# A binarised convolution block with attention: order of the first half convolutions, place of the group sums, operand of the variance

### What does this kernel compute?

```python
def _gn(v, G=32, eps=1e-05):
    g = v.reshape(B_, G, C_ // G, H_, W_)
    m = jnp.mean(g, axis=(2, 3, 4), keepdims=True)
    s = jnp.var(g, axis=(2, 3, 4), keepdims=True)
    return ((g - m) / jnp.sqrt(s + eps)).reshape(v.shape)

# block L0, on x tiled 4 times along the channels
out = bconv3x3(xr, w1, groups=4)              # signs of x and w
out = relu(batchnorm(out, bn1))
out = bconv3x3(out, w2, groups=4)             # signs again
out = batchnorm(out, bn2) * lambdas
out = relu(out.reshape(B, 4, 64, H, W).sum(axis=1) + identity)

# block L1
m = resize(masks, (B, 1, H, H), 'bilinear')
mid = x * m
atten = concatenate([mean(mid, 1), max(mid, 1), m], axis=1)
atten = sigmoid(conv7x7(atten, conv_w))
out = mid * atten
rn = (out - mean(out)) * rsqrt(var(out) + EPS) * in_gamma + in_beta   # over H, W
out = relu(5 * rn)

x = x + L0(_gn(x))
x = x + L1(_gn(x))
```

### What was edited?

TensorE's order in a turn of the loop becomes conv1(k, 1), turn 0, turn 1, conv2(k, 0), group_2, turn 2; before it was turn 0, turn 1, conv1(k, 1), group_2, turn 2, conv2(k, 0). The group sums of the second norm go to columns 508 and 509 of small[1] for the first 14 tiles, with waits of their own: TensorE waits for the reduction of turn 0, and VectorE for turn 2, before it reads them. The mix loses its wait for the variance. The variance plus epsilon is written to PSUM beside the sums and read from there, by one fused instruction for each tile. ScalarE makes the word of tile k before the relu of tile k-2, and takes the high sums before the gates. VectorE takes the low sums before the statistics.

```diff
--- before.py
+++ after.py
@@ -114,12 +114,12 @@
         bnst = sb("bnst", [P, 3, NT, 2, 6], F32)
         mv = sb("mv", [P, 3, NT, 2], F32)
         dm = sb("dm", [P, 2, NT], F32)
-        veps = sb("veps", [P, 2, NT], F32)
+
         nm1 = sb("nm1", [P, NT], F32)
         ve1 = sb("ve1", [P, NT], F32)
         r1 = sb("r1", [P, NT], F32)
         nmr1 = sb("nmr1", [P, NT], F32)
-        dm2 = sb("dm2", [P, NT], F32)
+
         b1 = sb("b1", [P, NT], F32)
         nm2 = sb("nm2", [P, NT], F32)
         ve2 = sb("ve2", [P, NT], F32)
@@ -224,8 +224,11 @@
             at = padded[:, PW + 1:PW + 1 + (H - 1) * PW + W]
             return bass.AP(at.tensor, at.offset, [list(at.ap[0]), [PW, H], [1, W]])
 
-        def group_at(t):
-            return small[1][:, AT_GROUP:AT_GROUP + 2 * t]
+        def group_at(t, m=2):
+            return small[1][:, AT_GROUP:AT_GROUP + m * t]
+
+        def group2_at(t, m=2):
+            return y[:, 0:m] if t >= POOL_X else small[1][:, AT_GROUP + 12:AT_GROUP + 12 + m]
 
 
         x_in = [sem(f"x_in{t}") for t in range(NT)]
@@ -250,7 +253,7 @@
         steps1, steps2 = sem("steps1"), sem("steps2")
         var1, var2 = sem("var1"), sem("var2")
         rstd1, rstd2, shift2 = sem("rstd1"), sem("rstd2"), sem("shift2")
-        bias1, shift1, square1 = sem("bias1"), sem("shift1"), sem("square1")
+        bias1, shift1 = sem("bias1"), sem("shift1")
         signed = sem("signed")
         conv1_done, worded1, gated_low, gated_high = (
             sem(n) for n in ("conv1_done", "worded1", "gated_low", "gated_high"))
@@ -699,13 +702,13 @@
                                    scale=sc3[:, t:t + 1]).then_inc(relu_half, 1)
 
             for k in range(1, NT):
+                words1(k, 0)
                 relu_block(k - 2)
-                words1(k, 0)
-                high_gates(k, 0)
-                low_gates(k, 0)
                 if k == 1:
                     keep_mask_h()
                 high_sums(k - 1, 1)
+                high_gates(k, 0)
+                low_gates(k, 0)
                 sign_x(k + 1)
                 if k == 1:
                     keep_mask_w()
@@ -760,18 +763,15 @@
                     stats_of(t, 2, o[:, t, :])
 
             def group_terms(n, a, z, nm, ve, mean, chain, count, var):
-                ps = (group_at(z - a) if n == 0 else y[:, 0:2]).rearrange("p (t m) -> p m t", m=2)
+                ps = (group_at(z - a, 3) if n == 0 else group2_at(a, 3)).rearrange("p (m t) -> p m t", m=3)
                 dve.tensor_scalar(nm[:, a:z], ps[:, 0, :], -1.0, None, ALU.mult).then_inc(mean, 1)
-                dve.tensor_scalar(veps[:, n, a:z], ps[:, 1, :], EPS, None, ALU.add).then_inc(chain, 1)
+                dve.tensor_scalar(ps[:, 2, :], ps[:, 1, :], EPS, None, ALU.add).then_inc(chain, 1)
                 dve.tensor_tensor(dm[:, n, a:z], mv[:, n, a:z, 0], ps[:, 0, :], ALU.subtract).then_inc(chain, 1)
                 dve.wait_ge(chain, 2 * count)
-                if z - a == 1:
-                    dve.scalar_tensor_tensor(ve[:, a:z], dm[:, n, a:z], dm[:, n, a:z], veps[:, n, a:z],
-                                             ALU.mult, ALU.add).then_inc(var, 1)
-                    return
-                dve.tensor_tensor(dm2[:, a:z], dm[:, n, a:z], dm[:, n, a:z], ALU.mult).then_inc(square1, 1)
-                dve.wait_ge(square1, count - 3)
-                dve.tensor_tensor(ve[:, a:z], dm2[:, a:z], veps[:, n, a:z], ALU.add).then_inc(var, 1)
+                for t in range(a, z):
+                    last = dve.scalar_tensor_tensor(ve[:, t:t + 1], dm[:, n, t:t + 1], dm[:, n, t:t + 1],
+                                                    ps[:, 2, t - a:t - a + 1], ALU.mult, ALU.add)
+                last.then_inc(var, 1)
 
             def terms1(n):
                 dve.wait_ge(group1, n + 1)
@@ -780,6 +780,8 @@
             def terms2(t):
                 if has(t):
                     dve.wait_ge(group2, t + 1)
+                    if 0 < t < POOL_X:
+                        dve.wait_ge(turned, turn_count(t - 1, 2))
                     group_terms(1, t, t + 1, nm2, ve2, mean2, steps2, t + 1, var2)
 
             def make_bias1(n):
@@ -923,8 +925,8 @@
                     keep_mask_rows()
                 if k in TERMS_AT:
                     make_bias1(TERMS_AT[k])
+                low_sums(k - 1, 1)
                 stats_x1(k - 2)
-                low_sums(k - 1, 1)
                 reduce_chunks(k - 3, 0)
                 reduce_chunks(k - 3, 1)
                 terms2(k - 2)
@@ -969,17 +971,22 @@
                 wait(pe, var1, n)
                 if n > 2:
                     wait(pe, pooled, 3 * (next(k for k in TERMS_AT if TERMS_AT[k] == n) - 3))
-                pe.matmul(group_at(z - a), cs[:, K_PAIR:K_PAIR + P],
-                          mv[:, 0, a:z, :].rearrange("p t m -> p (t m)"), start=True, stop=True).then_inc(group1, 1)
+                pe.matmul(group_at(z - a).rearrange("p (m t) -> p m t", m=2), cs[:, K_PAIR:K_PAIR + P],
+                          mv[:, 0, a:z, :].rearrange("p t m -> p m t"), start=True, stop=True).then_inc(group1, 1)
 
             def group_2(t):
                 if not has(t):
                     return
                 pe.wait_ge(local[1], t + 1)
-                wait(pe, y_added, t + 1 if t < NT - 2 else NT)
+                if t < POOL_X:
+                    pe.wait_ge(var1, 2 + sum(t + 2 >= k for k in TERMS_AT))
+                    if t > 0:
+                        pe.wait_ge(pooled, turn_count(t - 1, 0))
+                else:
+                    pe.wait_ge(y_added, NT)
                 if t == NT - 1:
                     pe.wait_ge(var2, t)
-                pe.matmul(y[:, 0:2], cs[:, K_PAIR:K_PAIR + P], mv[:, 1, t, :], start=True, stop=True)\
+                pe.matmul(group2_at(t), cs[:, K_PAIR:K_PAIR + P], mv[:, 1, t, :], start=True, stop=True)\
                   .then_inc(group2, 1)
 
             def window(row0, rows, s, src):
@@ -1027,10 +1034,6 @@
                 pe.wait_ge(low2, 2 * t + hh + 1)
                 if hh == 0:
                     wait(pe, y_added, t)
-                elif t < NT - 1:
-                    wait(pe, var2, t)
-                else:
-                    pe.wait_ge(var2, NT - 2)
                 if t == 0 and hh == 0:
                     pe.wait_ge(mix_ready, 1)
                     pe.wait_ge(beta_ready, 1)
@@ -1167,14 +1170,14 @@
                 mix(k - 1, 0)
                 if k == 1:
                     resize_mask_w()
+                conv1(k, 1)
                 if k == 3:
                     pe.wait_ge(mask_rows, 2)
                 turn(k - 3, 0)
                 turn(k - 3, 1)
-                conv1(k, 1)
+                conv2(k, 0)
                 group_2(k - 2)
                 turn(k - 3, 2)
-                conv2(k, 0)
                 mix(k - 1, 1)
                 attention(k - 3)
                 if k + 1 in TERMS_AT and TERMS_AT[k + 1] > 2:
```

### What does the profiler show before the change?

One profiled execution on the slowest core, in us unless ns is written; L12 is line 12 of the kernel. 1 busy time (PEld: TensorE's weight loads), 2 busy tenths in 40 slices (PEclk: granted clock), 3 DMA queues, 4 the chain that ended last, 5 costly groups with the idle time before them and its releaser, 6 DMA issues.

```text
span 228.1 us, 8994 instructions
## 1 busy us (share of the span) xinstructions
PE 199.2 (87%) x3807; PEld 124.3 (54%) x3807; DVE 167.2 (73%) x435; ACT 174.7 (77%) x230; POOL 154.8 (68%) x216
## 2 busy tenths in 40 slices
PE   8999996989799978998899989997999799898820
PEld 3556553646466546555665556565656466466810
DVE  2677264767766898967967899868576865988874
ACT  3697669888788886969888988989798978441293
POOL 8633552618161897779778979798959887846960
PEclk9999999999999999999999999999999999999955
DMA  6998005722218040834054405531352237134117
GB/s 212 317 282 316 11 5 162 196 90 65 82 39 234 20 141 7 256 102 138 9 164 122 136 12 149 142 80 68 117 170 65 83 80 210 42 105 145 71 70 282
DMA packets 12429, 28.48 MB, mean 125 GB/s; under 512 B 2293, under 2 KB 4213, under 8 KB 12389
## 3 DMA queue, kind: packets, MB, share of 16 engines
q1 hardware_dynamic: 11653, 26.84, 39.0%
q10 hardware_dynamic: 736, 1.06, 1.4%
HBM read 21.29 MB, written 6.61 MB: 122 GB/s over the span
## 4 chain that ended last, share of the span: by engine, by line
PE 30%; DVE 20%; POOL 19%; ACT 9%; DMA 8%; issue 8%; SPq 3%; POOLq 0%; DVEq 0%; ACTq 0%
DMA att_b<-attention_rows 8%; POOL o L416 7%; PE c L997 7%; POOL X L434 6%; PE c L1018 5%; DVE ve L769 5%; POOL o L429 4%; DVE bnst L737 4%; PE small L1079 4%; PE small L1087 3%; DVE red L816 3%; PE small L1067 3%; PE y L1042 2%; SPq L313 2%; PE c L1099 2%
## 5 line engine op out<-in xcount | busy, mean ns | idle before, releaser
L1018 PE MATMUL c<-S,w2t 64*32 64x392 f16 x2304 | 55.5, 331 | 1.2 <-issue 0.6
L997 PE MATMUL c<-E,w1t 64*128 64x420 f16 (+1 forms) x576 | 54.5, 330 | 0.7 <-ACT E L575 0.6
L797 DVE SCALAR_TENSOR_TENSOR RD<-RD,c 128x784 f16<-128x784 f16 x32 | 30.6, 956 | 27.2 <-ACT RD L603 27.2
L737 DVE BATCH_NORM_STATS2 bnst<-X 128x6 f32<-128x392 f32 x64 | 32.6, 552 | 17.0 <-POOL X L434 14.0
L1018 PEld LDWEIGHTS c<-S,w2t 64*32 64x32 f16 x2304 | 30.7, 92 | 20.6 <-issue 7.1
L997 PEld LDWEIGHTS c<-E,w1t 64*128 64x128 f16 x576 | 25.5, 94 | 22.5 <-issue 3.5
L1067 PE MATMUL small<-cs,o 128*112 128x130 f32 x196 | 28.7, 286 | 8.0 <-DVE red L818 7.5
L416 POOL TENSOR_TENSOR o<-o,mask_b 128x784 f32<-128x784 f32 x14 | 26.1, 1865 | 13.0 <-ACT o L625 13.0
L581 ACT ACTIVATE word<-c 128x840 int32<-128x840 f32 (+1 forms) x32 | 26.1, 815 | 9.5 <-PE c L997 9.3
L591 ACT ACTIVATE S<-word,thr_high 128x840 f16<-128x840 int16 (+1 forms) x32 | 30.6, 955 | 1.1
L1067 PEld LDWEIGHTS small<-cs,o 128*112 128x112 f32 x196 | 23.1, 176 | 13.7 <-DVE red L818 8.5
(11 more groups left out here) (134 smaller groups left out, 277.0 us busy)
## 6 DMA issues: line engine op xcount, KB each, us to landing
X<-in_x SPq DMA_DIRECT2D x16, 392.0 KB, 6.4
mask_b<-mask_rows SPq DMA_DIRECT2D x32, 196.0 KB, 3.4
out<-o SPq DMA_DIRECT2D x15, 392.0 KB, 3.8
att_b<-attention_rows SPq DMA_DIRECT2D x28, 196.0 KB, 4.9
o<-in_w ACTq DMA_DIRECT2D x1, 576.0 KB, 5.1
o<-in_masks SPq DMA_DIRECT2D x1, 512.0 KB, 7.0
band<-in_band SPq DMA_DIRECT2D x1, 441.0 KB, 9.2
cs<-in_cst SPq DMA_DIRECT2D x1, 434.0 KB, 4.7
```

Of the source, the lines that this page charges most:

```text
L737: dve.bn_stats(bnst[:, n, t, i, :], src[:, HALF * i:HALF * (i + 1)]).then_inc(stats[n], 1)
L797: dve.scalar_tensor_tensor(RD[:, hh, 1, :], RD[:, hh, 0, :], -IMG / TINY, second_sums(t, hh), ALU.mult, ALU.add).then_inc(low2, 1)
L997: mm = pe.matmul(c1[:, 512 - n * (1 - i):512 + n * i], w1t[64 * i:64 * i + 64, s, :], window(START[i][hh], ROWS[hh], s, E[64 * i:64 * i + ...
L1018: mm = pe.matmul(second_bank(t, hh)[at:at + Q32, LOW + HALF * i:LOW + HALF * (i + 1)], w2t[64 * r:64 * r + 64, s, q, :], window(RH * half_ ...
```

### How long did it take before?

| | before |
|---|---|
| median of 3 runs | 230.12 us (230.0 to 231.04) |
| the profiled execution, its time | 229.95 us |
| its span in the profile | 228.1 us |
| TensorE matmul busy | 199.2 us (87%) |
| ScalarE busy | 174.7 us (77%) |
| VectorE busy | 167.2 us (73%) |
| GpSimd busy | 154.8 us (68%) |
| granted TensorE clock, mean | 0.976 of full speed |
| the chain that ended last, shares | PE 30%, DVE 20%, POOL 19%, ACT 9%, DMA 8%, issue 8% |

### What was expected?

TensorE and ScalarE were taken as near limits, with a ceiling near 10 us; 10.2 us of two waits should mostly go, but ScalarE's slack leaves half, about 4 us: 226.1 us, range 222.5 to 229.6 us.

### What happened to the run time?

Change in run time: -1.1%.

| | before | after |
|---|---|---|
| median | 230.40 us (20 runs, beside after) | 227.97 us (227.06 to 230.21, 20 runs) |
| ratio to before | | 0.9891, interval 0.9871 to 0.9911 |
| the profiled execution, its time | 229.95 us | 227.68 us |
| its span | 228.1 us | 225.9 us |
| VectorE busy | 167.2 us | 152.0 us |

The kernel is 1.1% faster, about 2.5 us. In a second comparison the ratio was 0.992 (0.9883 to 0.9956).

What follows compares the result with a forecast made beforehand.

Steps and rivals of the forecast that it cites:

- The step on the variance: Second norm's variance on VectorE: 1.78 us on one element, seemingly held by GpSimd's addition; about 0.2 us with an operand in PSUM.
- a later place for the group sums: Group sums come about 1.7 us later behind conv2(k, 0), taking back most of the 1.6 us saved on the variance.
- The step on the third turn's wait: TensorE's third turn waits 7.5 us in eight waits for VectorE's reduction; conv2(k, 0) placed before it should hide the reduction.
- the 10.2 us of the two waits: TensorE's waits of third turn for the reduction (7.5 us) and mix for the variance (2.7 us) should mostly go.
- The step on the mix's wait: Mix's second half waits 2.7 us in five waits for the variance; moving group sums out of its bank removes that.
- The step on ScalarE's slack: ScalarE, busy 20.11 of 22 us from 126 to 148 us, has 1.9 us slack per stretch, leaving half: about 4 us.
- the ceiling of 10 us: Steady part, about seven stretches of 22 us: reordering gives at most about 1.4 us each, near 10 us in all.
- The way to the other side: conv2(k, 0) waits for later gates; group sums delay normalisation 0.3 us in each of 14 tiles: about 232 us; slower 0.14.

### Why was the prediction right in direction and within its range, and wrong about the cause?

**The main cause.** The change made the kernel faster because the short VectorE instructions that make the variance are no longer held while GpSimd works. Before the change the second norm's variance, on one element per partition, took between 1.10 and 1.92 us in eight tiles and 0.44 in one, where the shortest and the median of all 19 such instructions took 0.22 us: 11.2 us too much. The first norm's variances of four tiles at once were held too, twice 0.70 and 1.92 us for the square and the sum, where the fused ones now take 0.6 us together: some 4 us more. VectorE's busy time fell by 15.2 us (167.2 to 152.0). With its operand in PSUM the variance took 0.21 us even in the middle of a GpSimd addition (from 107.89 us, the addition from 107.68 to 109.52). That edit alone, for both norms and with nothing reordered, gave 0.9883 and 0.9847 of the time before; the whole change gave 0.9891 and 0.992. With the operand in SBUF again and the rest of the change kept, the kernel was 3% slower than before. The traces show where the gain begins: in the kernel before, the turn of the loop with the first long hold (1.92 us) lasts from 74.39 to 89.02 us, 14.6 us; with the operand alone it lasts 13.1 us, with the whole change 12.9. From there to the start of the last tile the operand alone gains another 1.9 us, the whole change 0.7.

The trace of the kernel before has both cases next to each other in one tile (L766, a difference, takes its second tensor from bank y, in PSUM; L769, the variance, takes both from SBUF):
```profile
144.28 1.86 POOL L461 TENSOR_TENSOR o<-o,X 128x784 f32<-128x784 f32 x1 [1.22 <-ACT o L637]
...
144.88 0.14 DVE L766 TENSOR_TENSOR dm<-mv,y 128x1 f32<-128x1 f32 x1
145.06 1.10 DVE L769 SCALAR_TENSOR_TENSOR ve<-dm,veps 128x1 f32<-128x1 f32 x1
```
In the middle of GpSimd's addition, which ends at 146.14 us, the first takes 0.14 us; the second, begun 0.18 us later, lasts until 146.16. All 16 of the first kind take 0.14 to 0.15 us, in every tile; the same operation, TENSOR_TENSOR, with both tensors from SBUF took the 0.70 and 1.92 us named above for four tiles at once.

**The step on the variance: mechanism right, weight wrong.** I read the hold rightly from two rows that ended together. For the 0.2 us with an operand in PSUM I named no row; the trace of the kernel before shows it in the lines above and in the median of 0.22 us, and after the change every one of these instructions took 0.21 to 0.22 us. But I wrote that a later place for the group sums would take most of it back and rested the gain on TensorE's order. I had looked at what the variance feeds (the power, the normalisation). On that path the hold hardly shows: GpSimd takes the power only when its own addition has ended, at 86.31 us after an addition up to 86.21, and the hold ended at 86.24. What the hold delays is the mix, which may not write its bank before the variance is read from it, and what stands behind the variance in VectorE's own order, the third reduction and the low sums. With the operand alone the mix's waits fell by 2.4 us and the third turn's by 1.3 us, and TensorE's idle time from 38 to 192 us fell from 11.1 to 7.8 us.

**The step on the third turn's wait, 7.5 us, taken for a gain: wrong.** The new order did remove it, but with the operand alone 6.2 us of it stayed and the kernel was at least as fast. No run shows a gain of TensorE's order by itself: put on top of the operand it cost time (1.0128 of before), and with VectorE's order too it gave 0.9833, no clear step from the operand alone. TensorE's waits turned into others: after the change conv2 waits 5.4 us for the low sums and the attention 1.8 us for the reduction. Over 154 us TensorE's idle time fell by 2.4 us, not by the 10.2 us of the two waits, nor by half of them.

**The step on the mix's wait, 2.7 us, gone by moving the sums to another bank: wrong in its means.** The wait went with the operand alone. The move brings waits of its own: a kernel with the operand, TensorE's and VectorE's new orders and ScalarE's old one took 0.9941 of the time before with the move and 0.9833 without it, though without it the mix waited 6.0 us for the variance.

**The step on ScalarE's slack, 1.9 us per stretch, halving the sum: near the mark by luck.** The 1.9 us come from the fullest of seven stretches; over all seven ScalarE was busy 18.7 of 22 us in the mean, which leaves 3.3. Half of the ceiling of 10 us is 5, and the step from there to 4 has no term. What the runs show is a limit in ScalarE's order, not in its busy time. In the changed kernel ScalarE's last relu waits 10.0 us for GpSimd's bias, ahead of the word, the gates and the high sums, and behind them VectorE's low sums free the bank of the next conv2. With the high sums ahead of the gates, the same work in another order, the time fell by 2 us more.

**The size, 4 us forecast against 2.5 us.** The forecast was too high and its range held; as it rested on the wrong step, that is luck. At the start of the last tile's first convolution the trace after is 3.4 us ahead (180.23 against 183.59 us). At the end of the span 2.2 us are left. The last tile gives back 1.2 us: its conv2 waits 0.6 us for the gates, its mix 1.0 us for the block's sum and the turn behind it 0.9 us for GpSimd, 2.5 us in all where the kernel before stands 1.0 us. The sum had no term for the end, where there is no next tile to work on.

**The way to the other side.** I named late gates for conv2(k, 0) and a delayed normalisation. The gates were not late in the steady part: up to the last tile no wait of 0.3 us or more of conv2 for them stands in the trace. The way's own sum doesn't come out either: 0.3 us in each of 14 tiles is 4.2 us, which about cancels the 4 us of gain and doesn't lead to 232 us. The true danger was VectorE: with the statistics ahead of the low sums the changed kernel took 246.53 us, 6% more than before. The change had swapped the two, and I gave that no price.

What stays open: why the changed kernel without one of its parts is 3 to 6% slower than the kernel before (the operand, TensorE's order, VectorE's order) is only read in part from the waits. In the traces of all three the granted clock fell: to 0.50 of full speed from 88 to 92 us without the operand, to 0.50 from 152 to 156 us without TensorE's order, to 0.67 from 104 to 108 us without VectorE's. How the operand's gain divides between the first and the second norm, and between the mix's wait and VectorE's own order, no run separated.

### What carries over to other kernels?

Look for short VectorE instructions whose durations spread widely (here 0.22 to 1.92 us on one element) and check whether they end with a GpSimd instruction; one operand moved to PSUM is a small edit and was worth the whole change (0.9883 and 0.9847 of the time before, against 0.9891 and 0.992). Price such a hold by everything that waits for the instruction, what stands behind it on its own engine and what needs its bank, not only by what its result feeds. An order that puts a matmul earlier also moves the moment at which its bank must be free, so the engine that empties the bank must be reordered with it (here 1.0128 of the time before without VectorE's new order, 0.9833 with it); and a wait removed is worth only what the next wait in that engine's order leaves (here 10.2 us of waits went and TensorE's idle time fell by 2.4 us). Such a sum should be read over all stretches: the fullest one gave 1.9 us of slack where the mean was 3.3.

### What did the runs show of the hardware?

The fused variance, with a tensor and a per-partition scalar from SBUF and the second tensor from PSUM, took 0.21 us beside a GpSimd addition of 1.84 us, in the changed kernel. With both tensors from SBUF it took 1.79 us beside such an addition, in the changed kernel with that operand taken back, and 1.78 us in the kernel before; both times it ended with the addition, within 0.02 us. The held instruction counts as busy for the whole time (VectorE was busy 167.2 us before and 152.0 us after), so the hold shows in its duration and not as idle time.

The granted clock of TensorE was 0.50 of full speed from 88 to 92 us, in the changed kernel with the operand back in SBUF, after TensorE had been busy 2.08 us from 84 to 88 us; from 96 to 100 us it was at full speed again. The hold of 1.6 us on a one-element instruction stands ahead of that: from the start of the attention to the second half of the first convolution TensorE then took 9.3 us, against 6.2 us in the changed kernel. With the operand alone the clock fell too, to 0.77 and 0.80 of full speed in the stretches from 36 to 40 and from 40 to 44 us, of which TensorE was busy 2.29 us in the first; the second convolution there took 3.11 us in place of 1.72. In the traces of the kernel before and of the changed kernel it stayed at full speed there, with TensorE busy 2.65 and 2.79 us in the first of the two stretches. It also stayed at full speed in the kernel with the operand and TensorE's order, where TensorE was busy only 1.83 us in that stretch. So no run here shows what lowers the clock, nor how much of the orders' effect lies in it.
